# Int8 cross-attention: full-row scores, paired weighings, chunk 0's values among the first units, and key scaling on GpSimd

### Which function is being tuned?

```python
q = fq_sym(LN(x) @ Wq + bq, axis=-1)          # 256 x 16 heads x 32, int8 per row
k, v = split(ctx @ Wkv + bkv)                 # 4096 x 16 heads x 32
k = fq_sym(k, axis=-1); v = fq_sym(v, axis=token)
p = fq_unsigned(softmax(q @ k.T * 32**-0.5))  # 256 x 4096 for each head, 0..255
x = x + (p @ v) @ Wp + bp
```

### Which lines change?

Four things are changed in the int8 stage. The queries are kept in a tile of 128 partitions for each head, with zeros outside the head's 32, so a score matmul contracts over 128 rows. The weighings of two tiles stand together in the order, after every second turning, and the turnings come three units behind the scores, with five buffers of probabilities in place of four. Chunk 0's value tiles leave the prologue for the first two units; the keys of chunk c are made 6 to 2 units ahead of its first unit, its values from 2 units ahead to 2 units behind. The multiplication of the keys by their inverse scales moves from VectorE to GpSimd. Besides, odd key tiles of chunk 0 use a second PSUM bank, the scale rows lie in four buffers of 1024, and VectorE casts more turned tiles.

```diff
+    NPR = 5
-        rows = [st.sb(f"rows{i}", [P, SC // 2]) for i in range(3)]
+        rows = [st.sb(f"rows{i}", [P, 1024]) for i in range(NP)]
-        qrows = st.sb("qrows", [P, NH // HC, TOK], BF16)
+        qrows = st.sb("qrows", [P, NH, TOK], BF16)
...
         def cast_on_vector(h, j):
-            return h // HC + 1 == CC and j % 4 == 0
+            if h // HC + 1 == CC:
+                return j % 2 == 0
+            return h % HC == 2 and j % 4 == 0
+
+        def product_bank(tile):
+            what, c, n = tile
+            return spare if what == "key product" and c == 0 and n % 2 else vp
...
+                pool.memset(qrows[:, :, :], 0.0).then_inc(s_zero, 1)
...
+                def scale_key(c, n):
+                    in_blocks = kf[n % KD][:, :].rearrange("p (b c) -> p b c", c=HD)
+                    inverse = stat[n % KD][:, 2, :].unsqueeze(2).to_broadcast([P, 4 * HC, HD])
+                    pool.wait_ge(s_ki, c * NS + n + 1)
+                    pool.tensor_tensor(in_blocks, in_blocks, inverse, ALU.mult).then_inc(s_kx, 1)
...
-                        mm = pe.matmul(wide[n % 2][:, z * 512:(z + 1) * 512], qrows[i * HD:(i + 1) * HD, c, t * P:(t + 1) * P],
-                                       keys[c % 2][i * HD:(i + 1) * HD, j * 512:(j + 1) * 512], start=True, stop=True)
+                        mm = pe.matmul(wide[n % 2][:, z * 512:(z + 1) * 512], qrows[:, h, t * P:(t + 1) * P],
+                                       keys[c % 2][:, j * 512:(j + 1) * 512], start=True, stop=True)
...
-                    act.copy(qrows[:, 2 * i:2 * i + 2, :].rearrange("p h n -> p (h n)"), part(e)).then_inc(s_ba, 1)
+                    act.wait_ge(s_zero, 1)
+                    for k in range(HC):
+                        rows_k = slice(HD * k, HD * (k + 1))
+                        act.copy(qrows[rows_k, 2 * HC * i + k:2 * HC * (i + 1):HC, :],
+                                 part(e)[rows_k, :].rearrange("p (h n) -> p h n", h=2)).then_inc(s_ba, 1)
...
                 def round_key(c, n):
                     k = kf[n % KD][:, :]
-                    in_blocks = k.rearrange("p (b c) -> p b c", c=HD)
-                    link(dve.tensor_tensor(in_blocks, in_blocks, spread(stat[n % KD][:, 2, :]), ALU.mult))
+                    dve.wait_ge(s_kx, c * NS + n + 1)
...
+    def product(kind, c, n, slot, per_slot):
+        for i in range(4):
+            place(slot + i // per_slot, kind + " product", c, 4 * n + i)
+        end = slot + 3 // per_slot
+        place(end, kind + " kept", c, n)
+        if kind == "value":
+            place(end + 1, "value peak", c, n)
+        else:
+            place(end + 1, "key rounded", c, n)
+            place(end + 4, "key turned", c, n)
+
     for c in range(cc):
         base = c * nu * ns
+        for n in range(ns):
+            if c == 0:
+                product("value", 0, n, 2 * n, 2)
+            else:
+                product("key", c, n, base - 6 * ns + 4 * n, 2)
+                product("value", c, n, base - 2 * ns + 4 * n, 2)
...
-        if n >= 1:
-            order += [("value product", 0, 4 * (n - 1) + t) for t in range(4)]
-            order += [("value kept", 0, n - 1), ("value peak", 0, n - 1)]
...
-        if n >= 2:
-            h, j = divmod(n - 2, ns)
-            steps.append(("weigh", h, j))
-            if j == ns - 1:
-                steps.append(("summed", h, 0))
+        if n % 2 and n >= 3:
+            for k in (n - 3, n - 2):
+                h, j = divmod(k, ns)
+                steps.append(("weigh", h, j))
+                if j == ns - 1:
+                    steps.append(("summed", h, 0))
...
+    lag = 3 * half
+    turns = [[] for _ in range(nu * cc * half)]
+    late = []
+    for n in range(heads * ns):
+        first = n + lag
+        hurried = (heads - hc) * ns + lag + (n - (heads - hc) * ns) * 5 // 6
+        slot = min(first, hurried) if n >= (heads - hc) * ns else first
+        (turns[slot] if slot < len(turns) else late).append(n)
...
-            if u >= 2:
-                order += values_steps((u - 2) * half + p)
+            for n in turns[u * half + p]:
+                order += values_steps(n)
```

More of the change, by code:

```diff
@@ L1267, in int8_cross_attention_stage @@
         value_scale = st.sb("value_scale", [P, CC])
-        qrows = st.sb("qrows", [P, NH // HC, TOK], BF16)
+        qrows = st.sb("qrows", [P, NH, TOK], BF16)
         qscale = st.sb("qscale", [P, NT, NH])
-        prob = [st.sb(f"prob{i}", [P, SC], U8) for i in range(4)]
+        prob = [st.sb(f"prob{i}", [P, SC], U8) for i in range(NPR)]
         vq = st.sb("vq", [P, SC], BF16)
@@ L1297, in int8_cross_attention_stage @@
         vp = st.ps("vp", [P, 512])
-        sums = st.ps("sums", [P, TOK])
+        spare = st.ps("sums", [P, 512])
+        sums = spare[:, 0:TOK]
         xt = [a[t].rearrange("p (k n) -> p k n", n=P) for t in range(NT)]
@@ L1330, in int8_cross_attention_stage @@
                 use_b[step] = len(use_b)
-        tiles = [(s[0], s[1], s[2] // 4) for s in order if s[0] == "key product" and s[2] % 4 == 0 or s[0] == "value product" and s[1] >= 1 and s[2] % 4 == 0]
+        tiles = [(s[0], s[1], s[2] // 4) for s in order if s[0] == "key product" and s[2] % 4 == 0 or s[0] == "value product" and s[2] % 4 == 0]
         counts = {"act": 0, "dve": 0}
@@ L1336, in int8_cross_attention_stage @@
                 who = "dve" if what == "turn" and cast_on_vector(x, i) or what == "query turned" and i % 2 or what == "finish" else "act"
-                counts[who] += 2 if what == "key turned" else 1
+                counts[who] += {"key turned": 2, "query turned": HC}.get(what, 1)
                 done_b[use_b[step]] = (who, counts[who])
@@ L1341, in int8_cross_attention_stage @@
                  "dve v_done v_copied summed sums_copied fold k_done k_kept "
-                 "eps var std normed x_turned xT_act xT_dve q_done q_kept q_rounded projected value_scale values_pool pool")
+                 "k_inverse k_scaled eps var std normed x_turned xT_act xT_dve q_done q_kept q_rounded projected value_scale values_pool pool")
         (s_a, s_ad, s_exp, s_b, s_ba, s_bd, s_vq, s_kw, s_ks, s_pk, s_sc,
          s_dve, s_vm, s_vc, s_sum, s_sumc, s_fold, s_kd, s_kk,
-         s_eps, s_var, s_std, s_norm, s_xt, s_xa, s_xd, s_qm, s_qk, s_qr, s_xo, s_vs, s_vp, s_pool) = (st.sem(n) for n in names.split())
+         s_ki, s_kx, s_eps, s_var, s_std, s_norm, s_xt, s_xa, s_xd, s_qm, s_qk, s_qr, s_xo, s_vs, s_vp, s_pool) = (st.sem(n) for n in names.split())
         s_wq, s_wp = st.sem("wq_loaded"), st.sem("wp_loaded")
         s_stored = [st.sem(f"scales_stored{i}") for i in range(2)]
-        s_rows = [st.sem(f"rows_loaded{i}") for i in range(3)]
+        s_rows = [st.sem(f"rows_loaded{i}") for i in range(NP)]
+        s_zero = st.sem("queries_zeroed")
         wp = wq
@@ L1377, in store_scales, with load_rows @@
                     sp.dma_start(scale_dram[c, n].rearrange("h t p -> (h t) p"), scale_rows[g % 2][:, :]).then_inc(s_stored[g % 2], 16)
-                def load_rows(h, half):
-                    r = 2 * h + half
+                def load_rows(h, p):
                     c = h // HC
                     for i in range(2):
[L1383 to L1388, removed]
+                        sp.wait_ge(s_stored[i], 16 * (c * NS // 2 + p + 1))
+                    if h >= 1:
+                        sp.wait_ge(s_ad, use_a["score", 2 * h - 1, p] + 1)
+                    src = scale_dram[c, 2 * p:2 * p + 2, h % HC, :, :].rearrange("n t p -> n (t p)")
+                    sp.dma_start(rows[p][:, :].rearrange("p (n x) -> p n x", n=2), src.partition_broadcast(P)).then_inc(s_rows[p], 16)
                 sp.dma_start(wq, A["x_wq"]).then_inc(s_wq, 16)
@@ L1429, in _ @@
                         round_values(c, n)
+                    elif what == "key kept":
+                        scale_key(c, n)
             @block.tensor
@@ L1435, in a_free @@
                         pe.wait_ge(s_ad, n - 1)
+                    elif n == 0:
+                        pe.wait_ge(s_xa, 1)
+                        pe.wait_ge(s_xd, 1)
                     else:
-                        pe.wait_ge(s_vc, NS - 4 + 2 * n + 2)
+                        pe.wait_ge(s_qk, NT)
                 def b_free(e):
@@ L1444, in products_free @@
                 def products_free(tile):
-                    at = tiles.index(tile)
-                    if at >= 1:
-                        what, c, n = tiles[at - 1]
+                    before = [other for other in tiles[:tiles.index(tile)] if product_bank(other) is product_bank(tile)]
+                    if before:
+                        what, c, n = before[-1]
                         if what == "key product":
@@ L1459, in key_product @@
                     for kc in range(KC):
-                        mm = pe.matmul(vp[:, t * P:(t + 1) * P], ctxT[:, kc, i * P:(i + 1) * P],
```

(78 more changed lines are left out.)

### Where does the old version spend its time?

How to read it: one execution, slowest core, us unless ns; L and a number is a source line. 1 busy time by engine, 2 the same in 40 slices (tenths; PEclk the granted TensorE clock), 3 DMA queues, 4 the chain that set the end, 5 groups by cost and what they waited for, 6 DMA issues and landing times. The chain is left out here.

```text
span 2420.4 us, 29910 instructions
## 1 busy us (share of the span) xinstructions
PE 2217.8 (92%) x10840; PEld 1491.4 (62%) x10840; DVE 1705.7 (70%) x3436; ACT 1148.2 (47%) x1832; POOL 421.3 (17%) x319
## 2 busy tenths in 40 slices
PE   3789999999999999887899698899998889899998
PEld 2566666666666666555777345565554367687786
DVE  7858877777777778977899595676777633745444
ACT  5743466666665656653333111377777833111111
POOL 6400033333333333443000000101011000000000
PEclk9899999999999999998899799999999589899999
DMA  4341100000101010002435500333323342756651
GB/s 145 117 170 35 48 18 31 9 31 9 31 9 31 9 31 14 10 1 104 157 137 177 201 1 26 95 80 86 97 75 84 96 157 74 275 216 231 236 217 68
DMA packets 65538, 220.16 MB, mean 91 GB/s; under 512 B 7088, under 2 KB 12464, under 8 KB 55152
## 3 DMA queue, kind: packets, MB, share of 16 engines
q1 hardware_dynamic: 65392, 218.25, 26.7%
HBM read 208.27 MB, written 9.96 MB: 90 GB/s over the span
## 5 line engine op out<-in xcount | busy, mean ns | idle before, releaser
L411 PE MATMUL wide_a<-wide_w,ctxT 128*128 128x256 f32 (+1 forms) x2048 | 436.1, 366 | 2.3 <-POOL wide_eps L380 2.3
L411 PEld LDWEIGHTS wide_a<-wide_w,ctxT 128*128 128x128 f32 x2048 | 367.0, 190 | 75.8 <-issue 35.2
L393 POOL TENSOR_TENSOR wide_sums<-wide_sums,wide_s 128x512 f32<-128x512 f32 x224 | 301.4, 1346 | 461.8 <-ACT wide_s L541 448.6
L436 PE MATMUL wide_scores<-wide_q,wide_keysT 128*128 128x512 f32 x512 | 238.4, 604 | 12.5 <-ACT wide_s L537 12.5
L446 PE MATMUL wide_o<-wide_s,wide_values 128*128 128x512 f32 x512 | 233.8, 600 | 3.5 <-ACT wide_s L541 3.5
L537 ACT COPY wide_s<-wide_scores 128x512 f32<-128x512 f32 x256 | 148.4, 585 | 175.7 <-PE wide_scores L436 174.0
L1806 DVE CUSTOM_DVE_ANT_0 int_kept<-int_a,int_rows 128x1024 f32<-128x1024 f32 x128 | 155.8, 1221 | 46.9 <-PE int_a L1546 37.6
L436 PEld LDWEIGHTS wide_scores<-wide_q,wide_keysT 128*128 128x128 f32 x512 | 87.9, 189 | 148.9 <-ACT wide_s L537 87.9
L599 DVE TENSOR_TENSOR wide_top<-wide_top,wide_s 128x512 f32<-128x512 f32 x240 | 165.6, 690 | 16.2 <-ACT wide_s L537 10.4
L2265 PEld LDWEIGHTS moe_bank<-moe_xb,moe_gate_up 128*128 128x128 f32 (+1 forms) x1536 | 162.0, 183 | 8.3 <-issue 8.3
L2265 PE MATMUL moe_bank<-moe_xb,moe_gate_up 128*128 128x96 f32 (+1 forms) x1536 | 162.6, 266 | 4.3 <-issue 4.3
(11 more groups left out here) (412 smaller groups left out, 3832.4 us busy)
## 6 DMA issues: line engine op xcount, KB each, us to landing
moe_gate_up<-hbm_m_gu SPq DMA_DIRECT2D x34, 1408.0 KB, 6.3
int_rows<-key_scales SPq DMA_DIRECT2D x32, 1024.0 KB, 8.3
moe_down<-hbm_m_down_a SPq DMA_DIRECT2D x34, 512.0 KB, 6.9
causal_wqkv<-hbm_wqkv SPq DMA_DIRECT2D x8, 1536.0 KB, 6.3
ctxT<-hbm_ctxT SPq DMA_DIRECT2D x4, 2048.0 KB, 16.1
ctxT<-hbm_wproj SPq DMA_DIRECT2D x8, 1024.0 KB, 8.0
ctxT_again<-hbm_ctxT SPq DMA_DIRECT2D x4, 2048.0 KB, 21.0
wide_unit<-hbm_ffn_units SPq DMA_DIRECT2D x27, 256.0 KB, 2.6
```

Of the source, the lines that this page charges most:

```text
L393: ins = pool.tensor_tensor(sums[0][:, :], before, part[:, j, :], ALU.add)
L411: mm = pe.matmul(a[h][:, j, cols], ctxT[:, kc, t * P:(t + 1) * P], w[g % 2][:, kc, cols], start=(kc == 0), stop=(kc == KC - 1))
L436: pe.matmul(sp_[j % 2][:, :], keysT[:, j, :], q[:, :], start=True, stop=True).then_inc(s_s, 1)
```

### What were the times without the change?

| what | value |
|---|---|
| time, median of 3 | 2420.05 us |
| profiled execution, its own time | 2422.17 us |
| profiled execution, span | 2420.4 us |
| mean granted TensorE clock | 0.953 |
| PE busy | 2217.8 us, 92% |
| DVE busy | 1705.7 us, 70% |
| ACT busy | 1148.2 us, 47% |
| POOL busy | 421.3 us, 17% |

### What was predicted before the run?

TensorE was taken to bound the stage, its work moving rather than shrinking. Terms -23 + 1 + 5 - 5 - 3 summed to -25 us, giving 2395 us, range 2374 to 2412.

### Did it help?

Slower: a run takes 0.54% more time than it did.

The changed kernel takes 2434.18 us (median of 4 runs, 2433.07 to 2437.01); the kernel before, on the same chip, 2420.44 us (2419.66 to 2422.63). The ratio is 1.0054, with a 95% interval of 1.0042 to 1.0066: 13.7 us slower.

The account below looks back on a forecast made before the run.

Parts of the forecast that it names:

- Leaving the prologue: Prologue: chunk 0's 64 value matmuls, 29 us, leave it; with 6 us given back for slower key tiles, -23 us.
- 8.5 us of idle time and about 5 us of lost clock are there to take them: First units: this room takes the returning 29 us, and half a chunk's values moves later; +1 us for first three chunks.
- Key scaling on GpSimd: Prologue key tiles: product takes 1.35 us on GpSimd in place of 0.69 on VectorE; 6 us given back.
- my strongest way to the other side: 32 key tiles: VectorE waits 1.35 us each for GpSimd, moved values find no idle time; 2438 us; slower given 0.08.
- Full rows: Last stretch: full-row scores fill more of the array, so the low clock may rise part of the time; -5 us.
- +5 for values and -5 for the clock: Last chunk gets 14.5 us of values, 5 showing; the clock may rise over two such stretches, -5 us.
- Paired weighings, second key bank: Int8 stage: weighings paired and a second bank for chunk 0's odd key tiles together save 3 us.

### Why was the prediction wrong?

I forecast 25 us faster, in a range of 2374 to 2412 us, and it became 13.7 us slower.

**The main cause.** The new places of the key and value tiles in the order of steps cost 27 us. With all of them put back, and every other part of the change kept, the kernel took 2408.72 us, 0.9942 of the one before, where the change gave 1.0054. 10 us of it is chunk 0's values among the first units (2426.74 us with them alone back in the prologue), and 17 us the rest: the later chunks' values are made until a chunk's third unit begins, so that their rounding, their turning and the key tiles fall into its fourth unit. That unit takes 23.5 us in place of 12.8, and TensorE stands 7.1 us of it; the three units ahead are 11.2 us shorter, and the four behind 3.7 us longer. How the 17 us divide between the crammed rounding and the places of the later products was not tried.

**Leaving the prologue: right in kind, 4 us too large.** I gave -23 us for the values that leave it; the first score came 19.0 us sooner.

**The step that failed: "8.5 us of idle time and about 5 us of lost clock are there to take them", +1 us for the first three chunks.** They grew by 25.4, 3.1 and 2.3 us, 30.8 in all. I treated TensorE's work as something that fills any idle time. Chunk 0's 8 value tiles came at one for each piece of score, through one bank of accumulators; at full clock a tile took 4.91 us with 0.78 us of standing. Before the first of them was emptied, ScalarE had an exponential to do that waited for scale rows, and TensorE stood 5.6 us. With a second bank for these tiles alone the kernel took 2422.13 us, 12.8 us less. Even then the move gained little or nothing: prologue and chunk 0 took 169.4 us together, and 168.9 with the values back in the prologue. The first units did not take the work for free. And I never asked what follows when values are finished later: their rounding is 9 us of GpSimd and about 5 of VectorE in each chunk, with TensorE's turnings behind it. TensorE was busy 97.4 of 109.9 us in chunk 1, where it had been 102.9 of 106.8. Its busy time fell by 5.5 us and its gaps grew by 8.6.

**Key scaling on GpSimd: 6 us given back, by its duration in the prologue; measured 13.3.** GpSimd's product took 1.05 us, less than the 1.35 I had put, but VectorE's order has the rounding right behind, so VectorE waited at 26 of the 32 tiles (33.4 us in all), up to 2.23 us where the tile stood behind the rounding of values; it had worked 0.69 us for each, 22 us in all. With the product back on VectorE and all else as in the change the kernel took 2422.6 us. This was my strongest way to the other side, priced at 2438 us; that figure is the forecast plus 43 us of waits, and leaves out both the 22 us that VectorE saves and the moved values that find no idle time. The effect is real, but not sufficient: with it kept and the places undone the kernel is 14 us faster than before. The single returns of 13.3, 12.8 and 27.1 us are not to be added, since they shorten partly the same stalls.

**Full rows: 5 us by the clock; measured 12.1 us, mostly by another way.** The kernel before took 2408.8 us with full rows and the small row buffers, and 2420.02 us with the buffers alone. The gain is in the changes between 32-row and 128-row matmuls. In chunks 1 and 2 the next matmul starts 0.53 us after the first of a 32-row score pair and 0.43 us after that of a full-row pair, and the pair itself starts 0.21 us after a 128-row product of 128 columns and 0.11 us with full rows. Worked out from these, at 32 pairs in a chunk of which somewhat over half follow a 128-row matmul, it is an estimate of 5 us for a chunk; chunk 2, at full clock in both kernels, is 3.3 us shorter. The Trainium skill, TensorEngine Tiling (Array Packing), Key Properties, says that changing the tiling mode drains TensorE. By that rule a 32-row score among 128-row matmuls pays at each change; the trace agrees, with 0.10 us on either side. The 32-column weighings pay too, in every kernel traced: the first starts 0.15 us behind the last transpose, where transposes follow each other in 0.06. The clock did move, from 0.50 to 0.67 over the last 46 us of scores. Beside the kernel with row buffers alone the last chunk is 2.9 us shorter (83.8 to 80.9), the most that the clock can have brought there; the first three, at a clock of 0.96 or more in both, are 12.2 us shorter (97.6, 108.3 and 106.1 to 94.3, 102.8 and 102.8).

**The last chunk: +5 for values and -5 for the clock.** Measured +3.9 us, with the clock up from 0.58 to 0.89. VectorE is busy 65.2 of 80.0 us there, after 56.3 of 76.1, since up to the last score it casts 11 tiles and not 5, and finds the maxima of 6 value tiles and not 2. TensorE, busy 60.5 of 80.0 after 64.6 of 76.1, no longer sets the pace, and the chunk grew in spite of the faster clock.

**Paired weighings, second key bank: -3 us.** With the tiles' places undone and these two, the longer lag, the casts and GpSimd's scaling kept, the ratio to the kernel before is 0.9942; the kernel before with full rows and row buffers alone has 0.9940. So together they are worth nothing within about 5 us. None of them was tried alone, so this stays open.

### What carries over to other kernels?

Idle time of the busiest engine in a stretch is no room for moved work until the step has a buffer to write into and the engine that empties it is free; look at the period it will have there, not at its duration. When a producer is moved later, follow its whole tail (maximum, rounding, turning) and see what shares its slot on every in-order engine. A step handed to a slower, idle engine costs the full wait if the engine that handed it over has the next step directly behind: here 33.4 us of waits for 22 us of work saved. And where a few narrow matmuls stand among wide ones, count the changes between them.

### What did the runs show of the hardware?

- At full clock a pair of 32-row score matmuls of 512 columns puts the next matmul 0.53 us behind the pair's first, a pair of 128-row ones 0.43 us, at nearly the same duration of one (384 and 379 ns); and the pair starts 0.21 us behind a 128-row float32 matmul of 128 columns where it is 32 rows high, 0.11 us where it is 128. Filling the rows with zeros cost nothing and saved 12.1 us.
- The granted clock was 0.50 for the last 46 us of scores, with TensorE busy 42.9 us (before) and 37.2 us (row buffers alone), and 0.67 with full rows at 30.2 us busy: being busy did not hold it up. The kernels with row buffers alone and with full rows differ in the rows of the score matmuls alone.
- Where GpSimd and VectorE round values side by side, one of the two is slower: VectorE's multiplication took 0.75 us while GpSimd's took 1.67, and 5 us later VectorE's took 1.40 while GpSimd's took 1.12. In the kernel before, the shortest of each were 0.74 and 1.12 us. The Trainium skill, GPSIMD Engine Reference, Specifications, says that GpSimd shares its interfaces to SBUF with VectorE, with contention for VectorE's instructions in a 2-port perf mode or with two SBUF inputs; the trace agrees that the two hold each other up, and does not show the mode. The changed kernel's timeline:

```profile
1677.92 0.75 DVE L1807 TENSOR_SCALAR int_vT<-int_vT,int_vstat 128x1024 f32<-128x1024 f32 x1
1677.99 1.67 POOL L1431 TENSOR_SCALAR int_vT<-int_vT,int_vstat 128x1024 f32<-128x1024 f32 x1 [47.57 <-DVE int_vstat L1799]
...
1682.81 1.12 POOL L1431 TENSOR_SCALAR int_vT<-int_vT,int_vstat 128x1024 f32<-128x1024 f32 x1
1683.07 1.40 DVE L1807 TENSOR_SCALAR int_vT<-int_vT,int_vstat 128x1024 f32<-128x1024 f32 x1
```
